# The last edge pass of a graph network: weighted rows summed as three bf16 parts instead of one f32

## The diff under test

The weighted rows, still made in f32 in `msg`, are taken apart into `pieces`: hi (bf16 of the row, on ScalarE), mid (bf16 of what remains, on ScalarE after a subtraction on VectorE) and lo (bf16 of what then remains, a second subtraction on VectorE). `soft_pe_sum` multiplies each of the three with the one-hot, which is now bf16 and laid out in pairs of tiles. The lags of the stages ahead of the sum are one smaller in most cases; those of the sum (7) and of the final addition (8) stay.

```diff
-                     "OH": buf("OH", [P, TPC, P], k=HOTS), "drel": buf("drel", [P, TPC])}
+                     "OH": buf("OH", [P, TPC // 2, P, 2], BF16, HOTS) if pairs else buf("OH", [P, TPC, P], k=HOTS),
+                     "drel": buf("drel", [P, TPC], BF16 if pairs else F32)}
...
+        def pair_one_hot(K, dve, c, h, turn):
+            S, B, at, b = K["S"], K["B"], K["at"], h % 2
+            dve.tensor_scalar(B["drel"][b][:], cols_of(dstf, c), base_bc[:, bass.ds(c, 1)], None, ALU.subtract).then_inc(S["drel"], 1)
+            dve.wait_ge(S[K["oh_user"]], at(c, HOTS))
+            dve.wait_ge(S["drel"], at(c))
+            pairs = B["drel"][b][:].rearrange("p (a o t) -> p a o t", o=1, t=2).broadcast_to([P, TPC // 2, P, 2])
+            dve.tensor_tensor(B["OH"][h % HOTS][:], pair_iota[:], pairs, ALU.is_equal).then_inc(S["oh"], 1)
...
         def soft_pe_sum(K, pe, c, h, turn):
-            pe.wait_ge(K["S"]["msg"], K["at"](c))
-            sum_by_node(K, pe, lambda j: K["B"]["msg"][h % 2][:, j, :], D + 1, c, h)
+            pe.wait_ge(S["lo_rows"], at(c))
+            pe.wait_ge(S["oh"], at(c))
+            pe.wait_ge(S["acc"], at(c, 2))
+            for j in range(TPC):
+                for k in range(3):
+                    ins = pe.matmul(ps[0:D + 1, 6 + h % 2, 0:P], B["pieces"][h % HOTS][:, k, j, :], B["OH"][h % HOTS][:, j // 2, :, j % 2],
+                                    start=(j == 0 and k == 0), stop=(j == TPC - 1 and k == 2))
+            ins.then_inc(S["sums"], 1)
+
+        def soft_act_hi(K, act, c, h, turn):
+            act.wait_ge(S["msg"], at(c))
+            act.wait_ge(S["sums"], at(c, HOTS))
+            act.activation(B["pieces"][h % HOTS][:, 0], B["msg"][h % 2][:], ACT.Copy).then_inc(S["hi_rows"], 1)
+
+        def soft_dve_rest(K, dve, c, h, turn):
+            S, B, at, m = K["S"], K["B"], K["at"], K["B"]["msg"][h % 2]
+            dve.wait_ge(S["hi_rows"], at(c))
+            dve.tensor_tensor(m[:], m[:], B["pieces"][h % HOTS][:, 0], ALU.subtract).then_inc(S["rest_rows"], 1)
+
+        def soft_act_mid(K, act, c, h, turn):
+            act.wait_ge(S["rest_rows"], at(c))
+            act.activation(B["pieces"][h % HOTS][:, 1], B["msg"][h % 2][:], ACT.Copy).then_inc(S["mid_rows"], 1)
+
+        def soft_dve_lo(K, dve, c, h, turn):
+            dve.wait_ge(S["mid_rows"], at(c))
+            dve.tensor_tensor(B["pieces"][h % HOTS][:, 2], B["msg"][h % 2][:], B["pieces"][h % HOTS][:, 1], ALU.subtract).then_inc(S["lo_rows"], 1)
...
         def soft_dve_msg(K, dve, c, h, turn):
-            dve.wait_ge(S["sums"], at(c, 2))
+            dve.wait_ge(S["lo_rows"], at(c, 2))
...
+                dve.tensor_copy(pair_iota[:], iota_f[:].rearrange("p (o n t) -> p o n t", o=1, t=1).broadcast_to([P, TPC // 2, P, 2])).then_inc(s_pairs, 1)
...
-                  {"dve": [(LEAD, one_hot), (LEAD + 4, soft_dve_add), (LEAD + 2, soft_dve_score), (LEAD, soft_dve_turned), (LEAD + 1, soft_dve_top), (LEAD + 2, soft_dve_row), (LEAD + 2, soft_dve_msg)],
-                   "act": [(0, copy_indices), (LEAD + 2, soft_act_ex), (LEAD, soft_act_prep), (LEAD + 2, soft_act_ratio)],
-                   "pe": [(LEAD + 2, soft_pe_spread), (LEAD + 2, soft_pe_peaks), (LEAD + 1, soft_pe_scores), (LEAD + 3, soft_pe_ratio), (LEAD + 3, soft_pe_sum)]},
-                  rows_user="msg", win_user="peaks", win_table=soft_dst, wcols=1, wroom=1, by_row=0, oht=BF16, paces=(None, ("spread", U - 2), ("scores", U - 3), ("sums", U - 1)))
+                  {"dve": [(5, pair_one_hot), (8, soft_dve_add), (6, soft_dve_rest), (5, soft_dve_score), (3, soft_dve_turned), (6, soft_dve_lo),
+                           (4, soft_dve_top), (5, soft_dve_row), (5, soft_dve_msg)],
+                   "act": [(0, copy_indices), (6, soft_act_mid), (5, soft_act_ex), (3, soft_act_prep), (5, soft_act_ratio), (5, soft_act_hi)],
+                   "pe": [(5, soft_pe_spread), (5, soft_pe_peaks), (4, soft_pe_scores), (6, soft_pe_ratio), (7, soft_pe_sum)]},
+                  rows_user="msg", win_user="peaks", win_table=soft_dst, wcols=1, wroom=1, by_row=0, pairs=True, oht=BF16, paces=(None, ("spread", 5), ("scores", 4), ("sums", 7)))
```

More of the change, by code:

```diff
@@ L714, in edge_pass @@
         def edge_pass(name, stages, src_table, cols, bufs, programs, rows_user, oh_user="sums", win_user="pre",
-                      last_stage="acc", win_table=None, wcols=0, wroom=0, edges=False, by_row=None, oht=F32, kept=0, paces=()):
+                      last_stage="acc", win_table=None, wcols=0, wroom=0, edges=False, by_row=None, pairs=False, oht=F32, kept=0, paces=()):
             with ExitStack() as scope:
@@ L1945, in soft_pe_sum @@
         def soft_pe_sum(K, pe, c, h, turn):
-            pe.wait_ge(K["S"]["msg"], K["at"](c))
-            sum_by_node(K, pe, lambda j: K["B"]["msg"][h % 2][:, j, :], D + 1, c, h)
+            S, B, at = K["S"], K["B"], K["at"]
+            pe.wait_ge(S["lo_rows"], at(c))
[7 more added lines that the diff above has]
+        def soft_act_hi(K, act, c, h, turn):
+            S, B, at = K["S"], K["B"], K["at"]
+            act.wait_ge(S["msg"], at(c))
[6 more added lines that the diff above has]
+        def soft_act_mid(K, act, c, h, turn):
+            S, B, at = K["S"], K["B"], K["at"]
+            act.wait_ge(S["rest_rows"], at(c))
+            act.activation(B["pieces"][h % HOTS][:, 1], B["msg"][h % 2][:], ACT.Copy).then_inc(S["mid_rows"], 1)
+        def soft_dve_lo(K, dve, c, h, turn):
+            S, B, at = K["S"], K["B"], K["at"]
+            dve.wait_ge(S["mid_rows"], at(c))
+            dve.tensor_tensor(B["pieces"][h % HOTS][:, 2], B["msg"][h % 2][:], B["pieces"][h % HOTS][:, 1], ALU.subtract).then_inc(S["lo_rows"], 1)
         def soft_dve_top(K, dve, c, h, turn):
@@ L2218, in gnn_kernel @@
         srci = edge_cols.enter_context(nc.sbuf_tensor("srci_again", [P, C, TPC], I32))
-        again = sem("edge_columns_again")
+        pair_iota = edge_cols.enter_context(nc.sbuf_tensor("pair_iota", [P, TPC // 2, P, 2], BF16))
+        again, s_pairs = sem("edge_columns_again"), sem("pair_iota")
         with nc.Block() as block:
@@ L2225, in _ @@
                 sp.wait_ge(again, 32)
+            @block.vector
+            def _(dve):
+                dve.tensor_copy(pair_iota[:], iota_f[:].rearrange("p (o n t) -> p o n t", o=1, t=1).broadcast_to([P, TPC // 2, P, 2])).then_inc(s_pairs, 1)
+                dve.wait_ge(s_pairs, 1)
         phase("after_sage2", "sage2", {"v": [(1, "mean"), (2, "xc"), (2, "var"), (3, "scores"), (2, "h")],
@@ L2229, in gnn_kernel @@
               [(soft, "hN", D + 2, "row", 3), (soft_dst, "tS", 1, "row", 3)])
-        edge_pass("soft", "drel oh idx oht pen scores top u peak hi rest mid lo joined peaks apart top_row less ratio rows spread e1 e2 e3 e4 ex msg scaled by part sums acc",
+        edge_pass("soft", "drel oh idx oht pen scores top u peak hi rest mid lo joined peaks apart top_row less ratio rows spread e1 e2 e3 e4 ex msg hi_rows rest_rows mid_rows lo_rows scaled by part sums acc",
                   soft, D + 2,
-                  [("msg", [P, TPC, D + 1], F32, 2), ("q", [P, 4], F32, 2), ("parts", [P, 6], BF16, 2), ("spread", [P, 2, TPC], F32, 2), ("e", [P, 5, TPC], F32, 2), ("apart", [1, P], F32, 2),
+                  [("msg", [P, TPC, D + 1], F32, 2), ("pieces", [P, 3, TPC, D + 1], BF16, HOTS), ("q", [P, 4], F32, 2), ("parts", [P, 6], BF16, 2), ("spread", [P, 2, TPC], F32, 2), ("e", [P, 5, TPC], F32, 2), ("apart", [1, P], F32, 2),
```

## What the kernel has to compute

```python
a_src, a_dst = (attn_w[:IN_FEATS, 0], attn_w[IN_FEATS:, 0])
e = jax.nn.leaky_relu(feature[src] @ a_src + feature[dst] @ a_dst, negative_slope=NEG_SLOPE)
emax = jax.ops.segment_max(e, dst, num_segments=N)
emax = jnp.where(jnp.isfinite(emax), emax, 0.0)
ex = jnp.exp(e - emax[dst])
denom = jax.ops.segment_sum(ex, dst, num_segments=N)
num = jax.ops.segment_sum(ex[:, None] * feature[src], dst, num_segments=N)
hm = jnp.where(denom[:, None] > 0, num / denom[:, None], 0.0)
h = jnp.concatenate([feature, hm], axis=1) @ lin_w.T + lin_b
return jax.nn.relu(h)
```

## Where the time went without the edit

| | before |
|---|---|
| median of three runs | 9244.46 us (9241.25 to 9246.72) |
| the profiled execution: its time, its span | 9246.85 us, 9245.1 us |
| a stretch inside the pass, 7800 to 8200 us: POOL busy | 308.86 us |
| DVE busy there | 281.13 us |
| PE busy there | 273.56 us |
| ACT busy there | 70.48 us |
| granted TensorE clock there | 0.56 |

### One profiled run, no edit

The page is one execution under the profiler, slowest core; times in us unless marked ns, Lnnn a source line. Parts: engine busy times, 40 slices in busy tenths (PEclk is TensorE's granted clock), DMA queues, the critical chain, the costliest instruction groups (busy, mean ns, idle before and its releaser), DMA issues. The chain is left out here.

```text
span 9245.1 us, 249396 instructions
## 1 busy us (share of the span) xinstructions
PE 7099.6 (77%) x84292; PEld 6268.2 (68%) x84292; DVE 6555.0 (71%) x18880; ACT 3173.5 (34%) x6051; POOL 4539.7 (49%) x3929
## 2 busy tenths in 40 slices
PE   6577566666666999999987999799975666666676
PEld 6344566656666888888876888788864555555555
DVE  3999444444435999999986888488864777767675
ACT  1000111111124666666654666366631111111111
POOL 1788777777710000000002666156633777777774
PEclk9866788888857999999997999699985565555555
DMA  5412333333303222322222334133422222222221
GB/s 62 57 41 43 95 100 102 103 99 100 102 19 95 92 92 92 91 92 91 91 74 74 102 103 101 55 102 102 102 64 37 51 50 50 49 50 51 49 52 41
DMA packets 718485, 697.74 MB, mean 75 GB/s; under 512 B 394630, under 2 KB 523494, under 8 KB 717864
## 3 DMA queue, kind: packets, MB, share of 16 engines
q1 hardware_dynamic: 590488, 539.53, 21.4%
q0 software_dynamic: 125776, 150.49, 8.7%
q10 hardware_dynamic: 1728, 0.25, 0.0%
HBM read 639.21 MB, written 50.66 MB: 75 GB/s over the span
## 5 line engine op out<-in xcount | busy, mean ns | idle before, releaser
L803 POOL DMA_INDIRECT soft_G<-soft,soft_idx x1568 | 1599.6, 1020 | 541.1 <-issue 476.8
L803 POOL DMA_INDIRECT msg_G<-msg_src,msg_idx x1176 | 1231.9, 1048 | 364.5 <-issue 352.2
L1763 POOL DMA_INDIRECT sage_chunk_rows<-sage_rows,chunk_src x672 | 1020.9, 1519 | 764.2 <-PE ps L1798 442.9
L668 POOL MEMSET acc<- 96x1280 f32 x30 | 34.4, 1163 | 2592.3 <-POOLq L2190 2286.5
L1807 ACT ACTIVATE sage_G<-ps 128x384 bf16<-128x384 f32 (+1 forms) x2100 | 1018.0, 485 | 683.7 <-PE ps L1818 681.5
L1818 PE MATMUL ps<-T,sage_ohT 128*128 128x192 bf16 x8232 | 1042.6, 248 | 29.6 <-DVE sage_ohT L1730 28.3
L1736 DVE TENSOR_SCALAR sage_ohd<-iota,sage_cols 128x256 bf16<-128x256 bf16 x4116 | 917.6, 285 | 198.6 <-PE ps L1830 194.1
L1610 PE MATMUL ps<-att_far,att_ohT 128*128 128x65 bf16 x15582 | 931.9, 195 | 143.6 <-DVE att_ohT L1549 86.1
L1830 PE MATMUL ps<-sage_G,sage_ohd 128*128 128x192 bf16 x8232 | 1020.5, 245 | 0.0
L1610 PE MATMUL ps<-acc,att_ohT 128*128 128x65 bf16 x15582 | 924.8, 194 | 0.7 <-issue 0.7
L908 PE MATMUL ps<-msg_OH,msg_msg 128*65 128x128 f32 x3136 | 525.9, 338 | 509.7 <-ACT msg_msg L953 509.7
(11 more groups left out here) (463 smaller groups left out, 14802.8 us busy)
## 6 DMA issues: line engine op xcount, KB each, us to landing
sage_rows<-srow SPq DMA_DIRECT2D x336, 320.0 KB, 3.4
acc<-pair_rows SPq DMA_DIRECT2D x196, 448.0 KB
att_rows<-pair_rows SPq DMA_DIRECT2D x147, 448.0 KB, 4.0
msg_edge<-edge_attr SPq DMA_DIRECT2D x196, 256.0 KB
msg_row<-dst_rows SPq DMA_DIRECT2D x196, 256.0 KB
soft_row<-dst_rows SPq DMA_DIRECT2D x196, 256.0 KB
soft_G<-soft,soft_idx POOLq DMA_INDIRECT x1568
sage_rows<-srow SPq DMA_DIRECT2D x84, 288.0 KB
```

Source lines behind the costliest of these rows:

```text
L668: done(pool.memset(acc[0:TOP, nodes], 0.0), "zeroed")
L803: eng.indirect_dma_start(B["G"][h][:, j, :], None, src_table, bass.IndirectOffsetOnAxis(ap=B["idx"][h][:, j:j + 1], axis=0)).then_inc(gath ...
L1763: pool.indirect_dma_start(chunk_rows[n % 2][:, j, :], None, sage_rows, bass.IndirectOffsetOnAxis(ap=chunk_src[:, n, j:j + 1], axis=0)).the ...
```

## Measured

The edit cost 0.72% of the run time.

The changed kernel takes 9315.5 us (8 runs, 9308.9 to 9323.3), the kernel before 9245.6 us beside it: a ratio of 1.0072, 95% interval 1.0061 to 1.0083. It is slower by about 70 us. The profiled execution took 9328.2 us with a span of 9326.4 us.

The account below looks back on a forecast made before the run. GpSimd's gathers were taken to bound the pass. Less stretching gave -23 us over 196 chunks, one more iteration cost about 5 us, the sum -18 us: 9227 us expected, between 9185 and 9280 in 8 of 10 cases.

Parts of the forecast that it names:

- GpSimd bounds the pass: In the pass, GpSimd's eight gathers a chunk follow each other with only 0.30 us between; a chunk takes 10.69 us.
- a gather waits for VectorE's long operations: A gather starting during a long VectorE operation on SBUF data ends about 0.83 us after it; about 0.7 us stretching a chunk.
- TensorE is off the path: The f32 sum's 16 matmuls of 417 ns a chunk become 24 cheaper ones, which doesn't count for the time.
- the price of the meetings: Gathers starting at any phase lose (d - 0.12)^2/2.5 us per VectorE operation: old one-hot 0.50, new 0.13, each subtraction 0.125.
- The prediction's case for the other side: Gather starts lock into product, new one-hot and a subtraction: 0.95 us stretching a chunk, about 9300 us; slower had 0.26.
- still keeps up, just: VectorE waits 1.47 us a chunk for the turned scores; its work grows by about 0.8 us, so it keeps pace.
- The extra iteration behind the last gather: At the end of the pass, one more iteration after the last gather costs about 5 us, an estimate.

## Afterwards

### Why the prediction was wrong

The main cause of the result: GpSimd's gathers set the time of this pass, a gather that starts while VectorE runs a long operation with both operands in SBUF waits for its end, and the change put such an operation, the first subtraction, where a gather starts in nearly every chunk. In the trace 170 gathers waited for it, 75.8 us in all, while the cheaper one-hot gave back 18 us. With both subtractions left out the kernel took 9128.7 us, by the ratios 1.9% less than with them. Over the eight kernels that were timed, GpSimd's idle time at these gathers was 539 to 541 us throughout, and only the gathers' own length moved:

| kernel | ratio to before | gathers, us | gathers, mean ns |
|---|---|---|---|
| before | 1 | 1599.6 | 1020 |
| changed | 1.0072 | 1663.6 | 1061 |
| changed, product and subtractions in halves | 1.0077 | 1665.1 | 1062 |
| changed, subtractions elsewhere in VectorE's order | 1.0027 | 1610.5 | 1027 |
| changed, without the second subtraction | 1.0019 | 1641.3 | 1047 |
| before, with the smaller lags alone | 0.9965 | 1563.7 | 997 |
| changed, subtractions with an operand in PSUM | 0.9923 | 1529.4 | 975 |
| changed, without both subtractions | 0.9880 | 1481.3 | 945 |

One ratio is out of order with its gathers, that without the second subtraction. The gathers are those of one execution, which for the reordered kernel was 11 us under its median (9247.3 and 9258.0 us), and the ratio without the second subtraction was taken on the chip where the kernel before took 9273.0 and not 9233.0 us.

Point by point:

- That GpSimd bounds the pass and that a gather waits for VectorE's long operations was right. 170 gathers waited for the first subtraction, which has both operands in SBUF. 167 started in an operation of the same width put in its place with one operand in PSUM, and none of them took over 0.95 us. The Trainium skill, "SBUF — State Buffer", section "Who interferes with whom", says of a VectorE instruction with two inputs in SBUF that it contends with a GpSimd instruction that reads SBUF, over a shared port pair that is an exclusive lock. The runs agree with that. The same section infers that such an instruction doesn't hold up the making of a DMA's descriptors. Here the measurement decides: these gathers are DMAs issued by GpSimd, and the 170 waited.
- That TensorE is off the path was right. The matmuls of its sum kept it busy for 3.6 us a chunk before (16 of them, 475.4 us over 131 chunks) and 2.8 us after (24, 354.4 us over 128), and the run without both subtractions, which keeps the 24, was the fastest.
- The step that failed was the price of the meetings: "if gathers start at any phase", an operation of d us costs (d - 0.12)^2/2.5 us. It gave the f32 one-hot 0.50 us a chunk, 98 us in all; it cost 20 us, so that making it cheaper won 18 us and not 72. It gave each subtraction 0.125 us, 24.5 us over the pass; the first cost 75.8 us and the second 6.5. Summed over the long operations of before, the formula came out near the measured total (0.6 to 0.7 us a chunk), which hid that the parts were wrong: 71 of the 117 us lay in the weighted product, for which it has 25. Most of those gathers had started in a short operation right ahead of the product (88 in the two that make the ratios' exponents) and waited for both, which a formula by single operations leaves out.
- Starts aren't spread over all phases, since a gather that has waited for an operation leaves at a fixed distance behind its end. In the changed kernel the next gathers start 1.13 and 2.38 us behind the product's end (medians). The first subtraction starts 2.22 to 2.24 us behind it in 124 chunks and 2.32 to 2.34 us in 47, so the second of these gathers starts 0.03 to 0.16 us into it and waits for nearly all of it. Behind the subtraction the gathers come out so that one starts in the next product in 188 of the 196 chunks. Moving the subtractions to other places in VectorE's order, with all work kept, took 0.45% off the changed kernel, and the first subtraction then stretched 9 gathers.
- The prediction's case for the other side named this mechanism, starts that lock into the product, the new one-hot and a subtraction at 0.95 us a chunk, and gave about 9300 us. Measured were 0.94 us a chunk and 9315 us; only the one-hot wasn't among the operations met. It had the smaller weight, as slower stood at 0.26. Counting over the pass of before which operation each gather starts in would have shown that the phase isn't free.
- That VectorE "still keeps up, just", with about 0.8 us more work a chunk, was right for the changed kernel: it still waited 0.57 us a chunk ahead of its maximum over the scores, and that maximum stayed 4.7 us behind the gathers from start to end. It was close to the limit. With an operand of each subtraction in PSUM the gathers went faster, at 10.24 us a chunk, and VectorE, at 10.38 us with no wait left, fell 27 us behind over the pass; some 25 us of that stood at the end of the time. So its load bounds what can be won from here, but was not what cost the 70 us.
- The extra iteration behind the last gather (the sum now comes two chunks behind the product instead of one), taken as 5 us, measured 7.4 us.

### What to carry to other kernels

When a stream of indirect DMAs on GpSimd sets the pace, don't price VectorE's work by its length: look in the timeline at which operations the gathers start in, over several periods. Here two periodic streams that delay each other fell into step, and the same operation of 0.69 us cost 0.39 us in every turn in one place and 0.02 us in another. What took time off the changed kernel was another place in the order (1.0072 to 1.0027, with every result kept) and one operand in PSUM (to 0.9923, which shows what the contention costs, as the results of those operations weren't used). Cutting an operation into two that follow without a gap did nothing.

### What the runs showed of the hardware

- A gather that starts together with a long operation of VectorE can get through at 0.94 us. In the kernel before, 66 gathers started between 0.02 us ahead of the f32 one-hot and 0.03 us behind its start, and none waited. In the changed kernel the 170 that started 0.03 us or more behind the start of the first subtraction waited. Those that wait end 0.81 to 0.84 us behind the operation.
- A short operation right ahead of a long one widens the window: in the kernel before, 95 of the gathers that waited for the product had started up to 0.24 us ahead of it.
- Between two halves of an operation that run without a gap the gather isn't let in: 1.66 us for the pair. Between other neighbours it is. In the changed kernel the gather at 8017.27 ends at 8018.44, 0.82 us behind the end of the transposed one-hot (8017.62), although the second subtraction had been running since 8017.53. So did 101 of the 102 gathers that waited for this one-hot. What makes the difference isn't shown.
- It works in the other direction for a cast. In the kernel before, from 8018 to 8020 us:

```profile
8018.10 0.95 POOL L803 DMA_INDIRECT soft_G<-soft,soft_idx  x1 [0.31 <-issue]
...
8018.63 0.42 DVE L1970 CAST soft_parts<-soft_q 128x2 bf16<-128x2 f32 x1
```

The cast of two columns took 0.42 us instead of 0.17 and ended with the gather, at 8019.05. All 73 long ones of this line in that trace ended with a gather.
